# Self-attention: moments of x taken in the prologue, x and x1 normalised by ScalarE

### What is the reference?

```python
def _layernorm(x, axis=-1, eps=1e-05):
    m = jnp.mean(x, axis=axis, keepdims=True)
    v = jnp.var(x, axis=axis, keepdims=True)
    return (x - m) / jnp.sqrt(v + eps)
...
    # _L0_attn_ref: 16 heads, latent q (192) and kv (64), rotary part of 64, causal softmax
    q_latent = x @ wq_down
    kv_latent = x @ wkv_down
...
    x = x + _L0_attn_ref(_layernorm(x, axis=-1), ...)
    x = x + _L0_xattn_ref(_layernorm(x, axis=-1), ctx_2048, ...)
    x = x + _L0_ffn_ref(_layernorm(x, axis=-1), ...)
```

### What was edited?

The mean and variance of groups 1 to 7 of x are taken in the prologue, from two staging buffers with loads of their own, and rstd and -mean * rstd of all these rows are computed there in one go. In the loop ScalarE normalises x with one activation a block, scale * x + bias, with a column of each. VectorE does the statistics and the square root of x1 as before, plus one operation for the bias, and ScalarE normalises x1. x_in is still loaded for each group.

```diff
--- before.py
+++ after.py
@@ -1065,10 +1065,13 @@
         var = sb("var", [P, JT])
         rstd = sb("rstd", [P, JT])
         scratch = sb("scratch", [P, JT])
+        shift1 = sb("x1_shift", [P, JT])
+        x_rstd = sb("x_rstd", [P, TOKENS // P])
+        x_shift = sb("x_shift", [P, TOKENS // P])
 
 
         GROUP_SIGNALS = ("x_loaded res_loaded ln_step xn_ready tp_ready xt_hi_ready xt_lo_ready kvt_ps_ready kvtok_ps_ready kvt_ready kvt_hi_ready "
-                         "kvt_lo_ready kvtok_ready o_ready x1_ready ln1_step xn1_ready stored").split()
+                         "kvt_lo_ready kvtok_ready o_ready x1_ready ln1_step ln1_ready xn1_ready stored").split()
         UNIT_SIGNALS = ("qa_ps_ready qr_ps_ready kr_ps_ready qa_ready q_raw_ready k_raw_ready q_shuffled k_shuffled q_turned k_turned q_cos_ready k_cos_ready q_ready k_ready "
                         "s_ps_ready max_ready shift_ready prob_ready inv_ready prob_n_ready pt_ps_ready prob_t_ready u_half_ready u_ps_ready u_hi_ready u_lo_ready").split()
         S = {n: sem(n) for n in GROUP_SIGNALS + UNIT_SIGNALS + ["pe_held", "dve_held"]}
@@ -1118,6 +1121,12 @@
             wkr = tmp("wkr", [P, HEADS * ROPE])
             wkv = tmp("wkv", [P, KD * P])
             mask_in = tmp("causal_in", [P, POS])
+            x_st = [tmp(f"x_st{i}", [P, JT, D]) for i in range(2)]
+            x_mean_var = tmp("x_mean_var", [P, TOKENS // P, 2])
+            x_var = tmp("x_var", [P, TOKENS // P])
+            x_scratch = tmp("x_scratch", [P, TOKENS // P])
+            x_st_in = [tsem(f"x_st_in{i}") for i in range(2)]
+            x_st_done = tsem("x_st_done"); x_step = tsem("x_step")
             pb = [prep.enter_context(nc.psum_tensor(f"fold{b}", [P, 512], F32)) for b in range(8)]
             nope_in = tsem("nope_in"); rank_in = tsem("rank_in"); wv_in = tsem("wv_in"); small_in = tsem("small_in")
             wo_in = [tsem(f"wo_in{i}") for i in range(WO_PIECES)]
@@ -1132,22 +1141,33 @@
 
             @block.sync
             def _(sp):
+                def load_x(g):
+                    if g > 2:
+                        sp.wait_ge(x_st_done, g - 2)
+                    sp.dma_start(x_st[g % 2][:], x_v[g]).then_inc(x_st_in[g % 2], 16)
+
                 sp.dma_start(x_in[:], x_v[0]).then_inc(S["x_loaded"], 16)
                 sp.dma_start(wqn[:], wq_nope_t).then_inc(nope_in, 16)
                 sp.dma_start(wkn[:], wk_nope_t).then_inc(nope_in, 16)
                 sp.dma_start(wqd[:], wq_down_t).then_inc(rank_in, 16)
                 for a in range(2):
                     sp.dma_start(unit_cols(rank_w[:, a, :])[:, :, 1:3, :], wq_rope[:, a].rearrange("r (s t c) -> r s t c", t=2, c=ROPE)).then_inc(rank_in, 16)
+                for g in (1, 2):
+                    load_x(g)
                 for half in (slice(0, KV_RANK), slice(KV_RANK, P)):
                     sp.dma_start(wkr[half, :], wk_rope).then_inc(small_in, 16)
                 sp.dma_start(wkv[:], wkv_down).then_inc(small_in, 16)
                 for dst, src in ((cos, rope_cos), (sin, rope_sin), (mask_in, causal), (ident, ident_in)):
                     sp.dma_start(dst[:], src).then_inc(small_in, 16)
+                for g in (3, 4):
+                    load_x(g)
                 sp.dma_start(wv[:], wv_up_t).then_inc(wv_in, 16)
                 by_head = "r (a h d) -> r a h d"
                 for i in range(WO_PIECES):
                     heads = slice(i * piece_heads, (i + 1) * piece_heads)
                     sp.dma_start(wo_sb[:].rearrange(by_head, a=2, h=HEADS)[:, :, heads, :], wo.rearrange(by_head, a=2, h=HEADS)[:, :, heads, :]).then_inc(wo_in[i], 16)
+                for g in range(5, NT):
+                    load_x(g)
 
             @block.tensor
             def _(pe):
@@ -1212,7 +1232,30 @@
                 stats_of(dve, step, x_in)
                 newton(dve, step)
                 normed(dve, x_in, xn).then_inc(S["xn_ready"], 1)
+                x_taken = 0
+
+                def x_next(ins):
+                    nonlocal x_taken
+                    x_taken += 1
+                    ins.then_inc(x_step, 1)
+                    dve.wait_ge(x_step, x_taken)
+
+                def x_moments(g):
+
+                    dve.wait_ge(x_st_in[g % 2], (g + 1) // 2 * 16)
+                    for j in range(JT - 1):
+                        dve.bn_stats(stats[:, j, :], x_st[g % 2][:, j, :])
+                    x_next(dve.bn_stats(stats[:, JT - 1, :], x_st[g % 2][:, JT - 1, :]))
+                    dve.sem_inc(x_st_done, 1)
+                    for j in range(JT - 1):
+                        dve.bn_aggr(x_mean_var[:, g * JT + j, :], stats[:, j, :])
+                    x_next(dve.bn_aggr(x_mean_var[:, g * JT + JT - 1, :], stats[:, JT - 1, :]))
+
+                for g in (1, 2, 3, 4):
+                    x_moments(g)
                 for n in range(8):
+                    if n in (3, 5, 7):
+                        x_moments(5 + (n - 3) // 2)
                     dve.wait_ge(wq_hi_done, n + 1)
                     part = slice((n % 4) * 512, (n % 4 + 1) * 512)
                     dve.tensor_tensor(wq_lo[:, n // 4, part], pb[n][:], wq_hi[:, n // 4, part].bitcast(F32), ALU.subtract).then_inc(wq_lo_done, 1)
@@ -1220,6 +1263,10 @@
                 dve.tensor_copy(mask[:].rearrange("p (b t) -> p b t", t=POS), mask_in[:].unsqueeze(1).broadcast_to([P, NB, POS]))
                 dve.tensor_tensor(wkr_lo[:], wkr[0:KV_RANK, :], wkr_hi[0:KV_RANK, :].bitcast(F32), ALU.subtract)
                 dve.tensor_tensor(wkv_lo[:].rearrange("p k m -> p (k m)"), wkv[:], wkv_hi[:].rearrange("p k m -> p (k m)").bitcast(F32), ALU.subtract)
+                later_x = slice(JT, TOKENS // P)
+                x_next(dve.tensor_scalar(x_var[:, later_x], x_mean_var[:, later_x, 1], EPS, None, ALU.add))
+                rsqrt_steps(dve, x_next, x_rstd[:, later_x], x_scratch[:, later_x], x_var[:, later_x])
+                dve.scalar_tensor_tensor(x_shift[:, later_x], x_mean_var[:, later_x, 0], -1.0, x_rstd[:, later_x], ALU.mult, ALU.mult)
                 for n in range(WO_PIECES):
                     dve.wait_ge(wout_hi_done, n + 1)
                     part = slice(2 * n, 2 * n + 2)
@@ -1258,10 +1305,11 @@
         G = BATCH // NB
 
 
-        STATS, NEWTON, NORM, TURN_X, LATENT, PROJECT = 0, 1, 2, 3, 4, 5
+        NORM, TURN_X, LATENT, PROJECT = 2, 3, 4, 5
         SCORES, TURN_P, MIX, OUT, RESIDUAL = PROJECT + 2, PROJECT + 3, PROJECT + 4, PROJECT + 5, PROJECT + 5
         NORM_OUT = RESIDUAL + 2
         BODY = 2 * PAIRS
+        END = PAIRS - 1
 
         class Step:
 
@@ -1525,8 +1573,28 @@
                 at.unit("u_ps_ready", u)
                 act.activation(u_hi[u % 2][:], u_ps[:], ACT.Copy).then_inc(S["u_hi_ready"], 1)
 
+            def norm_x(at, u):
+                if at.first(u):
+                    return
+                at.group("x_loaded", u, 16)
+                for j in range(JT):
+                    if isinstance(at.base, int):
+                        n = (at.base + u) // PAIRS * JT + j
+                        cols = slice(n, n + 1)
+                    else:
+                        cols = bass.ds(at.base * (BODY // PAIRS * JT) + (u // PAIRS * JT + j), 1)
+                    last = act.activation(xn[:, j, :], x_in[:, j, :], ACT.Identity, bias=x_shift[:, cols], scale=x_rstd[:, cols])
+                last.then_inc(S["xn_ready"], 1)
+
+            def norm_x1(at, u):
+                at.group("ln1_ready", u)
+                for j in range(JT):
+                    last = act.activation(xn1_sb[:, j, :], x1_sb[:, j, :], ACT.Identity, bias=shift1[:, j:j + 1], scale=rstd[:, j:j + 1])
+                last.then_inc(S["xn1_ready"], 1)
+
             steps(act, [(exps, SCORES, 1), (project, PROJECT, 1), (mix, MIX, 1), (turn_x, TURN_X, PAIRS), (latent, LATENT, PAIRS), (turn_p, TURN_P, 1),
-                        (latent_tokens, LATENT, PAIRS), (latent_again, LATENT + 1, PAIRS)])
+                        (latent_tokens, LATENT, PAIRS), (latent_again, LATENT + 1, PAIRS),
+                        (norm_x, NORM, PAIRS), (norm_x1, NORM_OUT + 2 + END, PAIRS)])
 
         @block.gpsimd
         def _(pool):
@@ -1559,19 +1627,6 @@
                     at.wait_part(name, u, LN_STEPS, taken, PAIRS)
                 return step
 
-
-            def stats_x(at, u):
-                if not at.first(u):
-                    at.group("x_loaded", u, 16)
-                    stats_of(dve, stepper(at, u, "ln_step", 0), x_in)
-
-            def newton_x(at, u):
-                if not at.first(u):
-                    newton(dve, stepper(at, u, "ln_step", 2))
-
-            def norm_x(at, u):
-                if not at.first(u):
-                    normed(dve, x_in, xn).then_inc(S["xn_ready"], 1)
 
             def turn_x(at, u):
                 i = u // PAIRS % 2
@@ -1629,14 +1684,9 @@
 
             def newton_x1(at, u):
                 newton(dve, stepper(at, u, "ln1_step", 2))
-
-            def norm_x1(at, u):
```

(9 more changed lines are left out.)

### Where does the old version spend its time?

How to read it: one execution, slowest core, us unless ns; L and a number is a source line. 1 busy time by engine, 2 the same in 40 slices (tenths; PEclk the granted TensorE clock), 3 DMA queues, 4 the chain that set the end, 5 groups by cost and what they waited for, 6 DMA issues and landing times. The chain is left out here.

```text
span 1978.2 us, 50785 instructions
## 1 busy us (share of the span) xinstructions
PE 1596.8 (81%) x15118; PEld 1262.7 (64%) x15182; DVE 1457.0 (74%) x5353; ACT 1119.8 (57%) x3148; POOL 1116.9 (56%) x1696
## 2 busy tenths in 40 slices
PE   7788888888897957888888888875777579999990
PEld 4566767676676745555555555543556469999980
DVE  3678887888989865777777777756776477777763
ACT  2566766667675734676767667653333255555550
POOL 0556656566565633666666666654666336766660
PEclk9789999999999987999999999986888789999995
DMA  6100101001010010110011001004665647777769
GB/s 169 49 12 12 33 12 34 23 33 34 12 34 23 23 59 7 34 32 24 29 32 32 30 23 32 32 22 153 203 213 170 208 85 117 120 117 117 116 101 345
DMA packets 109359, 146.31 MB, mean 74 GB/s; under 512 B 12684, under 2 KB 95628, under 8 KB 108524
## 3 DMA queue, kind: packets, MB, share of 16 engines
q1 hardware_dynamic: 78508, 95.78, 16.2%
q0 software_dynamic: 28416, 40.46, 11.4%
q10 hardware_dynamic: 2304, 8.39, 1.1%
HBM read 80.47 MB, written 68.30 MB: 75 GB/s over the span
## 5 line engine op out<-in xcount | busy, mean ns | idle before, releaser
L2020 POOL TENSOR_SCALAR_AFFINE_SELECT probs<-probs 128x254 f32<-128x254 f32 (+1 forms) x1024 | 324.8, 353 | 222.6 <-ACT probs L1978 220.3
L2086 DVE CUSTOM_DVE_ANT_0 banded<-s_q,band_sb 128x192 f32<-128x192 f32 x1024 | 304.8, 354 | 116.1 <-PE s_q L1864 116.0
L877 POOL DMA_INDIRECT sum<-ring,pair_at x144 | 224.5, 1559 | 143.1 <-issue 75.9
L1516 ACT ACTIVATE prob<-s_ps,shift 128x64 f32<-128x64 f32 x512 | 152.5, 324 | 205.5 <-DVE shift L1610 205.5
L1978 ACT ACTIVATE probs<-s_k 128x384 f32<-128x384 f32 x512 | 223.2, 489 | 65.6 <-PE s_k L1869 56.8
L1535 POOL TENSOR_TENSOR prob_n<-prob,row_sum 128x512 f32<-128x512 f32 x64 | 69.0, 1078 | 207.8 <-DVE row_sum L1615 207.8
L1864 PE MATMUL s_q<-qk 32*128 32x192 f32 x1024 | 120.8, 312 | 68.2 <-DVE q L2092 49.1
L1864 PEld LDWEIGHTS s_q<-qk 32*128 32x128 f32 x1024 | 78.5, 186 | 137.3 <-DVE row_max L2086 85.7
L1442 PE MATMUL u_ps<-prob_t,kv_tok 64*64 64x64 f32 x2048 | 92.1, 232 | 61.9 <-issue 32.9
L1974 ACT ACTIVATE qk<-qk_ps,one_row_sb 128x512 fp32r<-128x512 f32 x128 | 87.9, 687 | 88.8 <-PE qk_ps L1826 88.8
L1442 PEld LDWEIGHTS u_ps<-prob_t,kv_tok 64*64 64x64 f32 x2048 | 75.2, 141 | 83.1 <-issue 80.4
(11 more groups left out here) (282 smaller groups left out, 5407.8 us busy)
## 6 DMA issues: line engine op xcount, KB each, us to landing
ring<-pair_rows SPq DMA_DIRECT2D x144, 132.5 KB
x_in<-x SPq DMA_DIRECT2D x16, 512.0 KB, 4.4
half<-sum SPq DMA_DIRECT2D x12, 512.0 KB, 15.8
half<-sum ACTq DMA_DIRECT2D x12, 512.0 KB, 16.5
w_stage<-w_experts SPq DMA_DIRECT2D x16, 352.0 KB, 5.2
x_res<-x SPq DMA_DIRECT2D x8, 512.0 KB, 3.8
x<-x_sb SPq DMA_DIRECT2D x8, 512.0 KB, 2.9
xn<-xn_sb SPq DMA_DIRECT2D x8, 512.0 KB, 2.9
```

The lines of the kernel that those rows point to most:

```text
L877: pool.indirect_dma_start(sums[u % SUMS], bass.IndirectOffsetOnAxis(ap=pair_at[:, u % UNITS:u % UNITS + 1], axis=0), y[u % RING], None, co ...
L1516: last = act.activation(prob[u % 2][:, c], s_ps[:, c], ACT.Exp, scale=ATT_SCALE, bias=shift[u % 2][:, b:b + 1], accum_out=row_sum[u % 2][: ...
L2020: last = pool.affine_select(part, part, [[0, 2], [step, count]], ALU.is_ge, zero, base=least, channel_multiplier=-step)
L2086: last = dve.tensor_tensor_reduce(banded[h % 2][:, c], s_ps[h % 2][:, c], mask_in[:, c], scale=1.0, scalar=MASKED, op0=ALU.add, op1=ALU.ma ...
```

### How fast was the old version?

| | before |
|---|---|
| median of three runs | 1977.43 us |
| profiled execution: own time, span | 1980.21 us, 1978.2 us |
| mean granted TensorE clock | 0.925 |
| busy, share of the span: PE, DVE, ACT, POOL | 81%, 74%, 57%, 56% |
| 216 to 282 us (66 us of self-attention) busy: PE, DVE, ACT, POOL | 56.08, 58.73, 43.61, 40.15 us |
| VectorE line 1099, normalisation of x and of x1, busy | 22.2 us and 28.2 us, 32 each |

### Faster or slower?

The kernel now needs 1.6% less time.

The changed kernel takes 1948.85 us (median of 4 runs, 1944.65 to 1950.76) against 1979.03 us for the kernel before: ratio 0.9843, 95% interval 0.9831 to 0.9855, so 31 us or 1.6% faster.

What follows compares the result with a forecast made beforehand. VectorE was taken to end last in the loop's steps with layer-norm work. Loop savings of 40 + 7 - 5, about 42 us, less 9 us of prologue, gave 33 us: 1944 us, range 1924 to 1962 us.

Steps and rivals of the forecast that it cites:

- VectorE ends last where it does layer-norm work of x: Self-attention loop: ScalarE waits for VectorE's shift there; removing statistics, square root, normalisation saves 1.1, 3.8, 0.9 us a group.
- The pieces add up, so that the normalisation step saves 0.9 us of its own: Loop: x's three savings sum to about 5.8 us a group, 40 us; the normalisation step falls from 9.6 to 8.7.
- Normalisation of x1, 0.9 us a group: Loop: taking x1's normalisation off VectorE saves about as much as x's, some 0.9 us in eight groups, 7 us.
- ScalarE takes the passes for 0.3 us in each of two steps: Loop: eight passes a group, 0.4 us each, mostly inside ScalarE's wait for the shift; 5 us given back in all.
- Loop, 42 us: Self-attention loop: about 42 us saved, from 40 us for x and 7 for x1, less 5 for ScalarE's passes.
- Prologue, 9 us: Before the loop: seven more loads, late moments and small VectorE work make the loop begin about 9 us later.
- The sum, 33 us faster: Whole kernel: 42 us saved in the loop less 9 us of prologue gives 33 us, 1944 us.
- The way to the other side: Loop held by ScalarE and TensorE gains only 8 us, prologue grows by 18 us: 1987 us; chance of slower 0.06.

### Why the forecast came out right, and which of its steps did not

The main cause: the loop of self-attention got 44.9 us shorter, because in two of eight steps VectorE's work for x (the square root and the normalisation), and in a third its normalisation of x1, had held up the other engines: these steps became 3.4, 1.8 and 1.9 us shorter in the mean of groups 2 to 7. The prologue that computes the moments gives 11.7 us of it back. With the prologue's new work left out the kernel took 0.9764 of the time before, with it 0.9843.

- **VectorE ends last where it does layer-norm work of x: right for two steps of three.** The forecast had 1.1, 3.8 and 0.9 us a group for statistics, square root and normalisation, 40 us in seven groups. Measured were 0.05, 3.4 and 1.8 us in groups 2 to 7, and 39 us in all seven. That the sum fits is luck: the statistics brought almost nothing (8.89 us became 8.84; in three other executions without them, 8.4), and the normalisation twice what was told.
- **The pieces add up, so that the normalisation step saves 0.9 us of its own: wrong.** With only the normalisations moved to ScalarE the kernel gained 12 us (ratio 0.9937), with only the moments moved to the prologue 7 us (0.9965), together 31 us, some 12 us more than the sum. The step with the normalisation of x takes 9.7 us before, 9.3 with the first, 10.6 with the second and 7.9 with both, so it has two limits of nearly one length. One is the clock. In the square-root step TensorE stood 3.79 us, and then its matmuls took 0.63 us instead of 0.40, the granted clock being 0.56 between 267 and 271 us; with the normalisation on ScalarE and eight or more of twelve matmuls slow, the step still took 9.5 us or more. The other is VectorE's normalisation beside GpSimd, 4.1 us for four passes: with all matmuls fast, the step still took 9.7 us. Fillers that kept the clock up in the kernel before left the time where it was (ratio 0.9998), as the normalisation then took 4.12 us in all groups, and no longer 2.13 in four of them; with the fillers and the normalisation on ScalarE the step fell to 7.76 us in each of groups 2 to 7, the square root still in the loop. The change takes both away. Timeline of TensorE in the kernel before, where the wait and the slow matmuls show:

```profile
265.60 1.12 PE L1442 MATMUL u_ps<-prob_t,kv_tok 64*64 64x64 f32 x16 [3.79 <-issue]
...
267.24 0.63 PE L1359 MATMUL qa_ps<-xt_lo,wq_hi 128*128 128x512 f32 x1
...
270.85 0.40 PE L1359 MATMUL qr_ps<-xt_lo,wq_hi 128*128 128x512 f32 x1
```

  This agrees with the Trainium skill, "TensorE: Matmul & The Clock Gate", section "What's actually happening", by which the array is throttled by default and activity releases it.
- **Normalisation of x1, 0.9 us a group: half of it.** Its step fell from 9.93 to 8.04 us, 1.9 us.
- **ScalarE takes the passes for 0.3 us in each of two steps: wrong in both.** A pass of 128x256 took 0.59 to 0.60 us, not 0.4, four of them 2.07 us. Behind x1's normalisation the step is 9.5 us, 1.0 above the 8.5 that it takes with the passes on VectorE and the clock kept up; yet against the kernel before it got 0.5 us shorter, because there TensorE's low clock made it 10.0, which the forecast did not have. Behind x's normalisation the step got 0.8 us longer (10.5 to 11.3), but the passes explain only 0.1 to 0.2 of it: with them alone it was 10.7 us, with only the moments moved 11.2. Issued twice, the passes made the kernel 36 us slower than the change, for 31 us of work, so there was no idle time left for more.
- **Loop, 42 us: measured 44.9.** Over the whole loop: 39.2 us from the three steps of x, 11.4 from x1's normalisation and 3.6 from the step behind it; 5.3 us lost in the step where TensorE transposes x, 2.1 in the step ahead of the statistics, and 2.0 in the rest, mostly in the last group. The forecast had 40 + 7 - 5.
- **Prologue, 9 us: measured 11.7, by the right mechanism in part.** Group 5's load came at 43.3 us, after 10.5 us of waiting, and TensorE's second fold stood behind it. But with the last moments moved behind the fold, so that the fold ended at 48.1 us as before, the prologue still ended at 58.1 instead of 59.3 us. What costs is the serial rest: last loads, 2 us of moments each, 2.8 us of square root.
- **The sum, 33 us faster: measured 30 to 31.** Sign and size were right, but the size is in part luck, since misses of either sign cancel: the statistics (1.0 us a group too much) against the normalisation of x (0.9 too little), the loop (2.9 us too little) against the prologue (2.7 too little).
- **The way to the other side** (only 8 us of loop against 18 us of prologue) had a true core, as ScalarE holds the step behind x1's normalisation, but three steps lost 1.8 to 3.4 us each.

What stays open: why the statistics step gains so little, and why the step where TensorE transposes x gets longer once the moments are gone, was not tried; nor how much of the 3.4 us between the loops of the changed kernel and of the one without the prologue is chance.

### What carries over to other kernels?

In a pipeline whose steps are unequal, read the price of a piece from the step it stands in, but look one step further: a long wait of TensorE can lower its clock, and the next step then pays for it under another engine's name (9.6 us instead of 7.8 here). When two limits of a step are nearly equal, each of two experiments that lifts one of them shows nothing, or little, and only both show the gain (12 and 7 us apart, 31 together); so test parts in pairs before calling one of them useless. Work moved to an engine with idle time is free only if it lands in the idle time of that very step.

### What did the runs show of the hardware?

- VectorE's fp32 pass with two column operands, 128x256, took 0.35 to 0.40 us alone and 1.0 to 1.4 us beside GpSimd, about the length of a GpSimd operation on 128x512 (1.29 us), which itself did not get longer. The Trainium skill, "SBUF — State Buffer", section "SBUF: two separate sides", has VectorE and GpSimd share one pair of ports as an exclusive lock for a whole instruction, where VectorE's instruction has two SBUF inputs or runs in a two-port mode; the two lengths agree with that, and no run here looked at the ports themselves.
- VectorE's small operations show the same most clearly, those of the square root that took 1.2 us instead of 0.16 among them. In the kernel before, between 75 and 715 us, 293 such operations wrote tiles of 4 or 8 columns. The 213 that took under 0.25 us never began in the middle of a GpSimd operation (0.03 to 0.9 us after its start). The 80 others took 0.3 to 1.3 us, and every one of them ended within 0.04 us of the end of a GpSimd operation. VectorE, then GpSimd, in the kernel before:

```profile
259.49 1.20 DVE L72 SCALAR_TENSOR_TENSOR scratch<-rstd,var 128x4 f32<-128x4 f32 x1
260.73 1.20 DVE L73 TENSOR_TENSOR scratch<-scratch,rstd 128x4 f32<-128x4 f32 x1
261.96 0.16 DVE L74 SCALAR_TENSOR_TENSOR rstd<-scratch,rstd 128x4 f32<-128x4 f32 x1
```

```profile
259.39 1.28 POOL L1542 TENSOR_TENSOR q_cos<-q_raw,cos 128x512 f32<-128x512 f32 x1
260.64 1.27 POOL L1542 TENSOR_TENSOR k_cos<-k_raw,cos 128x512 f32<-128x512 f32 x1
```

- Speeding up TensorE alone made VectorE slower: kept at full clock, it pulled GpSimd's operations together, and the median VectorE pass that normalises x rose from 0.80 to 1.28 us (150 to 648 us), with no change in the kernel's time.
- In the kernel before, TensorE waited 2.4 us behind x1's normalisation in each of groups 2 to 7; in five of them matmuls of 0.63 us followed for 2 to 5 us, and the step took 9.9 us or more, in the second group none did, and it took 8.5. So a wait of that length lowers the clock at most times and not always. In the change the same matmuls took 0.39 to 0.40 us there (at 453.6 us), and the granted clock between 150 and 648 us is 0.98 to 1.00.
